# First-layer weights split at the beginning for all four experts; the last two tiles' value products on VectorE; output matmuls behind the next sums for four tiles

## The chip, the cores and the metric

One core of one Trainium2 chip runs the whole kernel. The time is the device time of one execution in microseconds (us). The kernel is a fixed program: each engine (TensorE or PE, VectorE or DVE, ScalarE or ACT, GpSimd or POOL, SyncE or SP) has its own list of instructions and executes it in order; the engines wait for one another by semaphores.

## The reference

A vision tower of one layer over 64 images: 12544 tokens of 192 values. All is float32.

```python
tokens = einsum('npd,hd->nph', patches, W) + b                # 64 x 196 tokens
# attention; q, k, v of one token are cut into 12 heads, and the einsum runs over heads:
def _sdpa_over_heads(q, k, v):
    s = einsum('bnqd,bnkd->bnqk', q, k) / sqrt(8)             # 12 x 12 scores for each token
    return einsum('bnqk,bnkd->bnqd', softmax(s), v)
y = (o1 - lam_full * o2) * (1.0 - LAMBDA_INIT)                # two subheads share v
h = tokens + y @ W_out.T                                      # input of the attention: layernorm(tokens)
# experts; input layernorm(h); each token goes to the best of four
expert = argmax(softmax(x @ gate_w + gate_b - gate_center))
out = h + gelu(x @ w1[expert] + b1[expert]) @ w2[expert] + b2[expert]
```

The attention mixes the 12 heads of one token, not tokens: it is elementwise work, with 12 x 12 scores and 12 x 12 x 16 value products a token.

## The kernel before

**Preparation** (`prepare`) loads weights, folds the gate into them and ends with all engines waiting for one another. SP also issues the first two groups of patches (`load_patches`) and, between them, the raw first-layer weights of experts 0 and 1 (`load_raw`).

**Attention** (`attend`) goes over 98 tiles of 128 tokens, in groups of 7 (14 groups). It is a software pipeline written out in full: in step s an engine does stage X of tile s - X_AT, and the order of the stages within a step is the order in the function of that engine. Stages, with their lags: patches times weights (0), standard deviation on POOL (1, for a pair of tiles), normalised tile by ScalarE (2), transposes and projections to q, k and v on TensorE (3), scores on VectorE (4, lines 627 and 656, with the maximum for a pair), probabilities (6), value products on POOL (7), sums (8), output (8), ScalarE's pass over the output (9), gate (10), choice (11), place (12), scatter of a token's row to its expert's region in DRAM by POOL (19).

The value products of a tile are 12 x 12 x 16 = 2304 products a token, in two instructions (1536 and 768 columns, line 800), of the weights of a pair (`weight`, the sum of the two subheads' probabilities, line 791) and v. TensorE then adds the 12 products of each output by 18 transposing matmuls that accumulate in PSUM (`p_yT`, line 487); ScalarE copies the result (`yT`, line 589); TensorE multiplies by the output weights and adds the tile's input (`p_o`, lines 524 and 526); ScalarE makes the mean, copies the row and squares it (lines 567, 570, 583). For the last tile of a group POOL makes the gate's values (lines 771 to 829), VectorE the choice and the places.

**Splitting the first-layer weights.** For each expert VectorE splits w1 into an upper part (a mask, line 614) and the rest (a subtraction, line 617), and SP stores both parts to DRAM (`store_part`). Only two buffers serve four experts: experts 0 and 1 are split in step 4; SP then stores them, loads experts 2 and 3 into the same buffers, and goes on with copies of the second-layer weights (lines 426 to 429). Experts 2 and 3 are split in step 105, at the end:

```python
SPLIT_IN = {4: (0, 1), N // 128 + 7: (2, 3)}
```

and SP stores them behind the last patches. In step 4 the split stands ahead of VectorE's first scores.

**Experts** (`experts`): when all rows are scattered and a table of tiles is made from the counts (lines 747 to 766), 36 tiles of 384 rows of one expert each are loaded, normalised, multiplied by both layers and scattered to the output. TensorE is busy nearly all that time. In what follows S95 stands for the sums of tile 95, O95 for its output matmuls; tiles 96 and 97 are the last pair, tile 97 ends the last group.

## Time and profile before

| | |
|---|---|
| median of 3 runs | 1241.64 us (1241.33 to 1243.53) |
| the profiled execution | 1240.77 us; span of its instructions 1238.8 us |
| busy share of the span | PE 91%, DVE 73%, POOL 71%, ACT 51% |
| mean granted clock of PE | 0.974 of full speed |
| attention, with the preparation | 0 to about 780 us |
| experts | about 780 to 1238.8 us |

The profile is one execution, recorded by the hardware profiler. It lists each instruction with its start and length on its engine, and what ended the idle time ahead of it. The chain that ended last is followed back from the last instruction: at each step to what released it, or to the instruction before it on its engine; the page sums it by line. In attention DVE and POOL are both busy nearly all the time; from about 690 us on the pipeline drains.

### The profile page before, as it was taken

The numbers are of one execution on the slowest core, as the hardware profiler recorded it, in microseconds if no ns is written. First come the engines' busy times: TensorE is split into PE (matmuls) and PEld (weight loads), VectorE is DVE, ScalarE is ACT, GpSimd is POOL, SyncE is SP. The second block draws the span as 40 slices with busy tenths as digits, with TensorE's granted clock in tenths as the row PEclk, the third lists the DMA queues.
The fourth block names the chain that finished last, engine by engine and source line by source line (L and its number), as shares of the span: only waits on it lengthen the run. The fifth ranks groups of instructions, "written<-read, shape, count | busy, mean of one in ns | idle before, by whom it ended". The sixth has DMA issues, their size and how long they took to land.

```text
span 1238.8 us, 24056 instructions
## 1 busy us (share of the span) xinstructions
PE 1125.1 (91%) x7728; PEld 1097.4 (89%) x7728; DVE 902.0 (73%) x1261; ACT 632.1 (51%) x2007; POOL 874.1 (71%) x851
## 2 busy tenths in 40 slices
PE   4789999999999999999999964299999999999995
PEld 3689999999999999999999963299999999999995
DVE  2699999999999999999999994244444444444441
ACT  0557666666666666666666641133343343333431
POOL 1177899999999999999999998335444454454452
PEclk9999999999999999999999987599999999999998
DMA  9872022031120220202200003777777777777770
GB/s 267 248 149 90 5 103 103 17 104 50 67 106 15 107 103 15 106 26 91 105 16 14 14 17 132 244 236 240 236 243 261 257 241 256 259 242 251 256 244 4
DMA packets 72209, 171.64 MB, mean 139 GB/s; under 512 B 23774, under 2 KB 45610, under 8 KB 67520
## 3 DMA queue, kind: packets, MB, share of 16 engines
q1 hardware_dynamic: 62240, 151.07, 37.5%
q0 software_dynamic: 9888, 19.54, 4.5%
q8 instruction: 45, 0.74, 0.3%
q14 instruction: 36, 0.29, 0.1%
HBM read 142.64 MB, written 31.68 MB: 141 GB/s over the span
## 4 chain that ended last, share of the span: by engine, by line
POOL 52%; PE 36%; issue 4%; DVE 2%; DMA 1%; ACT 1%; POOLq 0%; SPq 0%; DVEq 0%; ACTq 0%
POOL at_av_prod L800 34%; PE experts_p_oe L1096 17%; PE experts_p_he L1083 15%; POOL rows L814 8%; POOL at_weight L791 3%; POOL at_rstd L773 3%; PE experts_p_te L1072 2%; POOL at_rstd_h L773 2%; PE at_p_h L468 1%; DVE at_qk_prod L627 1%; POOL at_veps L771 1%; POOL at_shift L784 1%; DVE at_score L656 1%; DMA rows<-at_rows,at_slot 1%; PE at_p_yT L487 0%
## 5 line engine op out<-in xcount | busy, mean ns | idle before, releaser
L800 POOL TENSOR_TENSOR at_av_prod<-at_weight,at_qv 128x1536 f32<-128x1536 f32 x196 | 442.1, 2277 | 3.9
L627 DVE TENSOR_TENSOR at_qk_prod<-at_qv,at_p_qkv 128x2304 f32<-128x2304 f32 x98 | 249.9, 2550 | 14.8 <-ACT at_qv L604 9.4
L656 DVE TENSOR_REDUCE at_score<-at_qk_prod 128x288 f32<-128x2304 f32 x98 | 249.7, 2548 | 1.3
L1057 ACT ACTIVATE experts_hT<-experts_p_he,w 128x384 f32<-128x384 f32 x216 | 125.7, 582 | 231.4 <-PE experts_p_he L1083 226.7
L991 POOL DMA_INDIRECT out<-experts_y_out,experts_token x108 | 109.7, 1016 | 186.1 <-DVE experts_y_out L1038 177.3
L487 PE MATMUL at_p_yT<-ident,at_av_prod 128*128 128x128 f32 x1764 | 212.3, 275 | 13.0 <-POOL at_av_prod L800 12.9
L468 PE MATMUL at_p_h<-WT,x_sb 128*128 128x196 f32 x1176 | 214.5, 333 | 4.3 <-PEq L132 2.9
L1096 PE MATMUL experts_p_oe<-w,experts_hT 128*128 128x192 f32 x1296 | 216.6, 326 | 0.0
L487 PEld LDWEIGHTS at_p_yT<-ident,at_av_prod 128*128 128x128 f32 x1764 | 197.4, 143 | 14.7 <-POOL at_av_prod L800 14.7
L1096 PEld LDWEIGHTS experts_p_oe<-w,experts_hT 128*128 128x128 f32 x1296 | 209.8, 190 | 0.0
L1083 PE MATMUL experts_p_he<-experts_xn_part,w_part 128*128 128x384 f32 x1080 | 200.9, 344 | 1.8 <-DVE experts_xn_part L1026 1.8
L468 PEld LDWEIGHTS at_p_h<-WT,x_sb 128*128 128x128 f32 x1176 | 195.2, 193 | 5.0 <-issue 2.9
L1083 PEld LDWEIGHTS experts_p_he<-experts_xn_part,w_part 128*128 128x128 f32 x1080 | 190.3, 190 | 2.2 <-issue 2.2
L515 PE MATMUL at_p_qkv<-at_w_qkv,at_xT 128*128 128x288 f32 x980 | 153.3, 303 | 27.1 <-DVE at_qk_prod L627 24.8
L515 PEld LDWEIGHTS at_p_qkv<-at_w_qkv,at_xT 128*128 128x128 f32 x980 | 132.7, 188 | 38.0 <-issue 36.1
L1038 DVE TENSOR_TENSOR experts_y_out<-experts_p_oe,experts_h1b 128x192 f32<-128x192 f32 x108 | 38.7, 358 | 128.3 <-PE experts_p_oe L1096 128.3
L814 POOL DMA_INDIRECT rows<-at_rows,at_slot x98 | 103.0, 1051 | 18.0 <-issue 12.2
L1012 DVE TENSOR_SCALAR experts_xn_e<-experts_x_in,experts_mv_e,experts_rstd_e 128x256 f32<-128x256 f32 x108 | 41.0, 437 | 69.0 <-POOL experts_rstd_e L974 69.0
L524 PE MATMUL at_p_o<-WoT,at_yT 128*128 128x196 f32 x392 | 81.6, 330 | 2.0 <-ACT at_yT L589 1.8
L552 ACT COPY at_h_sb<-at_p_h 128x196 f32<-128x196 f32 x98 | 31.4, 321 | 94.0 <-PE at_p_h L470 91.4
L979 POOL TENSOR_TENSOR experts_h1b<-experts_x_in,w 128x576 f32<-128x576 f32 x36 | 46.5, 1293 | 33.9 <-DMA out<-experts_y_out,experts_token 33.9
L541 ACT CAST at_xT<-at_p_xT 128x256 fp32r<-128x256 f32 x98 | 36.5, 373 | 64.4 <-PE at_p_xT L458 64.4
(143 smaller groups left out, 1500.6 us busy)
## 6 DMA issues: line engine op xcount, KB each, us to landing
w_part<-w_part SPq DMA_DIRECT2D x36, 1536.0 KB, 6.5
x_sb<-xT SPq DMA_DIRECT2D x84, 448.0 KB
w<-w_rows SPq DMA_DIRECT2D x36, 675.0 KB, 3.9
experts_x_in<-rows SPq DMA_DIRECT2D x36, 288.0 KB, 3.3
experts_x_in<-rows SPq DMA_DIRECT2D x36, 103.5 KB, 3.1
w_part<-at_w_high SPq DMA_DIRECT2D x4, 768.0 KB, 4.7
w_part<-w SPq DMA_DIRECT2D x4, 768.0 KB, 6.4
w_rows<-w SPq DMA_DIRECT2D x4, 576.0 KB, 12.7
```

The costliest lines, as they stand in the source:

```text
L468: nc.tensor.matmul(p_h[:, 0:DG], x_sb[t.half][:, k, t.slot * 128:(t.slot + 1) * 128], c["WT"][:, k, :], start=k == 0, stop=False)
L487: mm = nc.tensor.matmul(p_yT[:, k, 0:128], av_prod[t.two][:, at:at + 128], c["ident"][:], is_transpose=True, start=n == 0, stop=n == piece ...
L515: mm = nc.tensor.matmul(p_qkv[:, half, 0:QKV_HALF], xT[:, xp, :], w_qkv[wp][:, k, half * QKV_HALF:(half + 1) * QKV_HALF], start=n == 0, st ...
L524: mm = nc.tensor.matmul(p_o[:, 0:DG], yT[:, k, :], c["WoT"][:, k, :], start=k == 0, stop=False)
L627: nc.vector.tensor_tensor(qk_prod[:], q.broadcast_to([128, HEADS, HEADS, DV]), k, ALU.mult).then_inc(qk_done, 1)
L656: nc.vector.reduce_sum(score[t.parity][:, t.two * HEADS:(t.two + 1) * HEADS] .rearrange("p h k s -> p (h k s)"), qk_prod[:].rearrange("p ( ...
L800: last = nc.gpsimd.tensor_tensor(piece.rearrange("p (k h d) -> p k h d", k=HEADS, h=h1 - h0), w[:, :, h0:h1].broadcast_to(shape), v.unsque ...
L814: nc.gpsimd.indirect_dma_start(dram["rows"][0:ALL_ROWS, :], bass.IndirectOffsetOnAxis(ap=slot[t.half][:, t.slot:t.slot + 1], axis=0), rows ...
L991: nc.gpsimd.indirect_dma_start(out, bass.IndirectOffsetOnAxis(ap=token[u][:, i:i + 1], axis=0), y_out[u][:, i, :], None, bounds_check=N - ...
L1057: nc.scalar.activation(hT[:, m, :], p_h[(KH * u + m) % 4][:, 0:TILE], ACT.Gelu, bias=b1[u][:, m:m + 1]).then_inc(gelu_done, 1)
L1083: mm = nc.tensor.matmul(p_h[(KH * u + m) % 4][:, 0:TILE], w1_part[u][:, wp, k, m * 128:(m + 1) * 128], xn_part[u][xp][:, k, :], start=n == ...
L1096: mm = nc.tensor.matmul(p_o[(SLOTS * u + i) % 2][:, 0:D], hT[:, k, i * 128:(i + 1) * 128], w2[u][:, k, :], start=k == 0, stop=k == KH - 1)
```

## The change

Three edits.

1. All four experts' w1 are split in step 4. Experts 2 and 3 get their own buffers in a new tensor, `area`, that the value products and the rows use later; so the first value product (tile 0, on POOL) first waits until all four stores have landed. SP loads all four raw weights ahead of the second group of patches; one store of 1536 KB takes the place of two of 768 KB. Nothing of it stands at the end any more.
2. The value products of tiles 96 and 97, and the weights of that pair, are made by VectorE: the weights into PSUM (`weight_v`, in `p_e`), the products into tensors that are free by then (`qk_prod`, and the patch buffer 0). POOL doesn't make them.
3. For tiles 94 to 97 the output matmuls stand one step later, behind the sums of the next tile. The sums of tiles 95 and 97 go to `p_xT` (which the transposes no longer use), those of 96 to `p_yT`, so that the sums of tile 96 need not wait for the copy of tile 95.

```diff
-    SPLIT_IN = {4: (0, 1), N // 128 + 7: (2, 3)}
+    SPLIT_IN = {4: range(E)}
...
+    BY_VECTOR = (N // 128 - 2, N // 128 - 1)
+    TAIL = N // 128 - 4
...
+        def sums_in(t):
+            return p_xT if t.tile > TAIL and t.two else p_yT
...
-            for e in range(2):
-                store_part(e)
-                sp.wait_ge(w_stored, 32 * (e + 1))
-                load_raw(sp, c, a, e, e + 2)
+            for e in range(E):
                 sp.wait_ge(w_low, e + 1)
+                sp.dma_start(dram["w1_part"][e], c["w1_split"][e]).then_inc(w_stored, 16)
...
-                    pe.wait_ge(av_done, t.tile + 1)
-                    wait(pe, yt_copied, t.tile)
+                    if t.tile in BY_VECTOR:
+                        pe.wait_ge(value_done, BY_VECTOR.index(t.tile) + 1)
+                    else:
+                        pe.wait_ge(av_done, t.tile + 1)
+                    wait(pe, yt_copied, t.tile if t.tile <= TAIL else t.tile - 1)
...
                     mm.then_inc(yt_done, 1)
+                output(At(i, u, OUT_AT + 1), True)
                 t = At(i, u, PLACE_AT)
...
+            def output(t, behind):
+                if not t.there or (t.tile >= TAIL) != behind:
+                    return
+                pe.wait_ge(yt_copied, t.tile + 1)
+                wait(pe, h1_done, t.tile)
...
+                t = At(i, u, AV_AT)
+                if t.there and t.tile in BY_VECTOR:
+                    if not t.two:
+                        dve.wait_ge(prob_done, t.pair + 1)
+                        nc.vector.tensor_tensor(weight_v, prob[t.parity][:, :, :, 0], prob[t.parity][:, :, :, 1],
+                                                ALU.add).then_inc(weight_v_done, 1)
+                        dve.wait_ge(weight_v_done, 1)
...
+                    for at, h0, h1 in ((0, 0, HA), (HEADS * DA, HA, HEADS)):
...
+                        last = nc.vector.tensor_tensor(
+                            piece.rearrange("p (k h d) -> p k h d", k=HEADS, h=h1 - h0),
+                            w[:, :, h0:h1].broadcast_to(shape), v.unsqueeze(2).broadcast_to(shape), ALU.mult)
+                    last.then_inc(value_done, 1)
...
                 t = At(i, u, AV_AT)
-                if t.there:
+                if t.there and t.tile not in BY_VECTOR:
+                    if t.tile == 0:
+                        pool.wait_ge(w_stored, 16 * E)
```

TensorE before, from the places of group 12 (`at_p_rank`) on; `at_h0_sb10` to `at_h0_sb13` in an output's third matmul belong to tiles 94 to 97:

```order
L502 MATMUL at_p_rank<-at_chosen_b,ones_b 128x4 x7
L524 MATMUL at_p_o<-WoT,at_yT 128x196 x2
L526 MATMUL at_p_o<-at_h0_sb10,ident 128x196
L487 MATMUL at_p_yT<-ident,at_av_prod1 128x128 x18
L524 MATMUL at_p_o<-WoT,at_yT 128x196 x2
L526 MATMUL at_p_o<-at_h0_sb11,ident 128x196
L487 MATMUL at_p_yT<-ident,at_av_prod0 128x128 x18
L524 MATMUL at_p_o<-WoT,at_yT 128x196 x2
L526 MATMUL at_p_o<-at_h0_sb12,ident 128x196
L487 MATMUL at_p_yT<-ident,at_av_prod1 128x128 x18
L524 MATMUL at_p_o<-WoT,at_yT 128x196 x2
L526 MATMUL at_p_o<-at_h0_sb13,ident 128x196
```

and now:

```order
L515 MATMUL at_p_rank<-at_chosen_b,ones_b 128x4 x7
L499 MATMUL at_p_xT<-ident,area 128x128 x18
L543 MATMUL at_p_o<-WoT,at_yT 128x196 x2
L545 MATMUL at_p_o<-at_h0_sb10,ident 128x196
L499 MATMUL at_p_yT<-ident,at_qk_prod 128x128 x18
L543 MATMUL at_p_o<-WoT,at_yT 128x196 x2
L545 MATMUL at_p_o<-at_h0_sb11,ident 128x196
L499 MATMUL at_p_xT<-ident,x_sb0 128x128 x18
L543 MATMUL at_p_o<-WoT,at_yT 128x196 x2
L545 MATMUL at_p_o<-at_h0_sb12,ident 128x196
L543 MATMUL at_p_o<-WoT,at_yT 128x196 x2
L545 MATMUL at_p_o<-at_h0_sb13,ident 128x196
```

O94 to O96 now each stand behind the sums of the next tile.

VectorE before, from the probabilities of the last pair to the choice of the last group:

```order
L649 TENSOR_TENSOR at_prob0<-at_score0,at_p_e 128x576
L719 TENSOR_REDUCE at_slot0<-at_place_c 128x7
L614 TENSOR_SCALAR at_w1_high0<-w1_0 128x1536
L617 TENSOR_TENSOR w1_0<-w1_0,at_w1_high0 128x1536
L614 TENSOR_SCALAR at_w1_high1<-w1_1 128x1536
L617 TENSOR_TENSOR w1_1<-w1_1,at_w1_high1 128x1536
L682 TENSOR_REDUCE at_p_e<-at_gate_sb 128x7
```

and now:

```order
L668 TENSOR_TENSOR at_prob0<-at_score0,at_p_e 128x576
L756 TENSOR_REDUCE at_slot0<-at_place_c 128x7
L697 TENSOR_TENSOR at_p_e<-at_prob0 128x288
L705 TENSOR_TENSOR at_qk_prod<-at_p_e,at_qv5 128x1536
L705 TENSOR_TENSOR at_qk_prod<-at_p_e,at_qv5 128x768
L705 TENSOR_TENSOR x_sb0<-at_p_e,at_qv6 128x1536
L705 TENSOR_TENSOR x_sb0<-at_p_e,at_qv6 128x768
L719 TENSOR_REDUCE at_p_e<-at_gate_sb 128x7
```

The two splits are gone; the weights and four pieces of value products stand in their place.

SP before, from the raw weights on (`x_sb1` is the second group of patches, `w1_part` the store):

```order
L862 DMA w1_0<-w1 128x768
L862 DMA w1_0<-w1 64x768 x2
L862 DMA w1_1<-w1 128x768
L862 DMA w1_1<-w1 64x768 x2
L257 DMA x_sb1<-xT 128x896 x6
L132 UNCONDITIONAL_BRANCH
L408 UNCONDITIONAL_BRANCH
L413 DMA rows<-at_pad 128x591 x3
L417 DMA w1_part<-at_w1_high0 128x1536
L418 DMA w1_part<-w1_0 128x1536
L862 DMA w1_0<-w1 128x768
L862 DMA w1_0<-w1 64x768 x2
```

and now, from the third expert on (the first two stand ahead as before):

```order
L904 DMA area<-w1 128x768
L904 DMA area<-w1 64x768 x2
L904 DMA area<-w1 128x768
L904 DMA area<-w1 64x768 x2
L257 DMA x_sb1<-xT 128x896 x6
L132 UNCONDITIONAL_BRANCH
L425 UNCONDITIONAL_BRANCH
L430 DMA rows<-at_pad 128x591 x3
L434 DMA w1_part<-w1_0 128x3072
L434 DMA w1_part<-w1_1 128x3072
L434 DMA w1_part<-area 128x3072 x2
```

The raw weights of experts 2 and 3 now stand ahead of the second group of patches, the stores follow one another, and the copies of the second-layer weights come right behind.

## Rows read from the trace of the kernel before

**Rows 1.** The page, chain that ended last, by line.

```profile
POOL at_av_prod L800 34%; PE experts_p_oe L1096 17%; PE experts_p_he L1083 15%; POOL rows L814 8%; POOL at_weight L791 3%; POOL at_rstd L773 3%; PE experts_p_te L1072 2%; POOL at_rstd_h L773 2%; PE at_p_h L468 1%; DVE at_qk_prod L627 1%; POOL at_veps L771 1%; POOL at_shift L784 1%; DVE at_score L656 1%; DMA rows<-at_rows,at_slot 1%; PE at_p_yT L487 0%
```

**Rows 2.** The chain in order of time at the end of attention: start us, us, what.

```profile
762.78 0.38 ACT at_yT L589
763.20 0.93 PE at_p_o L524 x4
...
764.50 0.42 ACT at_unread L567 x2
...
765.87 0.22 POOL at_veps_h L771
```

**Rows 3.** Timeline of POOL there: start, us, engine, line, instruction [idle before <-releaser].

```profile
746.18 1.41 POOL L791 TENSOR_TENSOR at_weight<-at_prob 128x288 f32<-128x288 f32 x1
747.67 6.57 POOL L800 TENSOR_TENSOR at_av_prod<-at_weight,at_qv 128x1536 f32<-128x1536 f32 x2
...
756.04 4.46 POOL L800 TENSOR_TENSOR at_av_prod<-at_weight,at_qv 128x1536 f32<-128x1536 f32 x2
```

**Rows 4.** Timeline of DVE there.

```profile
744.32 0.95 DVE L614 TENSOR_SCALAR at_w_high<-w 128x1536 int32<-128x1536 int32 x1
745.31 1.76 DVE L617 TENSOR_TENSOR w<-w,at_w_high 128x1536 f32<-128x1536 f32 x1
746.98 1.42 DVE L614 TENSOR_SCALAR at_w_high<-w 128x1536 int32<-128x1536 int32 x1
748.44 4.38 DVE L617 TENSOR_TENSOR w<-w,at_w_high 128x1536 f32<-128x1536 f32 x1
```

**Rows 5.** Timeline of PE there.

```profile
738.66 4.10 PE L487 MATMUL at_p_yT<-ident,at_av_prod 128*128 128x128 f32 x18 [4.45 <-POOL at_av_prod L800]
...
744.51 2.13 PE L487 MATMUL at_p_yT<-ident,at_av_prod 128*128 128x128 f32 x18
```

**Rows 6.** The page, costliest groups, line 627.

```profile
L627 DVE TENSOR_TENSOR at_qk_prod<-at_qv,at_p_qkv 128x2304 f32<-128x2304 f32 x98 | 249.9, 2550 | 14.8 <-ACT at_qv L604 9.4
```

**Rows 7.** The chain in order of time, first sums and output.

```profile
72.30 1.97 PE at_p_yT L487 x18
...
75.58 0.66 PE at_p_o L524 x4
76.24 0.33 PE at_p_o L526 x2
```

**Rows 8.** Timeline of POOL at the beginning.

```profile
35.32 0.19 POOL L771 TENSOR_SCALAR at_veps<-at_squares 128x2 f32<-128x2 f32 x1 [7.32 <-ACT at_unread L575]
35.60 0.73 POOL L773 TENSOR_TENSOR at_rstd<-at_veps,at_neg_half 128x2 f32<-128x2 f32 x1
36.40 0.20 POOL L784 TENSOR_TENSOR at_shift<-at_neg_mean,at_rstd 128x2 f32<-128x2 f32 x1
...
61.43 0.67 POOL L791 TENSOR_TENSOR at_weight<-at_prob 128x288 f32<-128x288 f32 x1 [6.15 <-DVE at_prob L649]
...
146.25 0.67 POOL L791 TENSOR_TENSOR at_weight<-at_prob 128x288 f32<-128x288 f32 x1 [3.78 <-DVE at_prob L649]
```

**Rows 9.** Timeline of DVE, first multiply of tile 0.

```profile
44.63 2.56 DVE L627 TENSOR_TENSOR at_qk_prod<-at_qv,at_p_qkv 128x2304 f32<-128x2304 f32 x1 [9.40 <-ACT at_qv L604]
```

**Rows 10.** Timeline at the beginning, ScalarE's first normalisation.

```profile
38.14 0.48 ACT L595 ACTIVATE at_xn<-at_h_sb,at_shift,at_rstd 128x128 f32<-128x128 f32 x1
```

**Rows 11.** Timeline at the beginning, raw weight loads on SP's queue.

```profile
14.04 3.64 SPq L862 DMA_DIRECT2D w<-w  x6
...
41.05 1.49 SPq L862 DMA_DIRECT2D w<-w  x3
```

**Rows 12.** Waits of SP: engine, line, waited for, us, times, longest.

```profile
SPq L132 <- PEq L132: 5.7, 1, 5.7
```

**Rows 13.** Busy time by stretch: length, five engines (instructions), PE clock, DMA share, GB/s.

```profile
35.00:40.00 5.00, 2.86 (x20) 2.54 (x19) 0.24 (x1) 2.49 (x10) 1.11 (x3) 1.00 1.01 388
55.00:60.00 5.00, 3.19 (x22) 2.95 (x21) 4.89 (x6) 3.60 (x12) 0.20 (x2) 1.00 1.07 161
```

More of the change, by code:

```diff
@@ L303, in attend @@
         weight = sb("weight", [128, 2 * HEADS, HEADS])
-        av_prod = [sb(f"av_prod{i}", [128, HEADS * D]) for i in range(2)]
+        av_prod = [c["area"][:, i * HEADS * D:(i + 1) * HEADS * D] for i in range(2)]
         xT = sb("xT", [128, 3, 128], F32R)
@@ L307, in attend @@
         yT = sb("yT", [128, 2, 128])
-        rows = [sb(f"rows{i}", [128, GT, ROW]) for i in range(2)]
+        at = 2 * HEADS * D
+        rows = [c["area"][:, at + i * GT * ROW:at + (i + 1) * GT * ROW].rearrange("p (j d) -> p j d", j=GT)
+                for i in range(2)]
         neg_mean_h = sb("neg_mean_h", [128, 1])
@@ L321, in attend @@
         number = sb("number_f", [128, GT])
-        w1_high = [sb(f"w1_high{i}", [128, 2, HID]) for i in range(2)]
         pad = sb("pad", [128, SLOTS, ROW])
@@ L432, in _ @@
                 load_patches(sp, c, a, g % 2, g * GTOK)
-            for e in range(2, E):
-                store_part(e)
             sp.wait_ge(table_done, 3)
@@ L518, in step @@
                     mm.then_inc(qkv_done, 1)
-                t = At(i, u, OUT_AT)
-                if t.there:
-                    pe.wait_ge(yt_copied, t.tile + 1)
-                    wait(pe, h1_done, t.tile)
-                    for k in range(2):
-                        mm = nc.tensor.matmul(p_o[:, 0:DG], yT[:, k, :], c["WoT"][:, k, :],
-                                              start=k == 0, stop=False)
-                    mm = nc.tensor.matmul(p_o[:, 0:DG], c["ident"][:], h0_sb[t.u][:], start=False, stop=True)
-                    mm.then_inc(out_done, 1)
+                output(At(i, u, OUT_AT), False)
+            def output(t, behind):
[3 more added lines that the diff above has]
+                wait(pe, h1_done, t.tile)
+                for k in range(2):
+                    mm = nc.tensor.matmul(p_o[:, 0:DG], yT[:, k, :], c["WoT"][:, k, :],
+                                          start=k == 0, stop=False)
+                mm = nc.tensor.matmul(p_o[:, 0:DG], c["ident"][:], h0_sb[t.u][:], start=False, stop=True)
+                mm.then_inc(out_done, 1)
             loop(pe, step)
@@ L793, in step @@
                         pool.wait_ge(weight_done, t.pair + 1)
+                if t.there and t.tile not in BY_VECTOR:
                     wait(pool, yt_done, t.tile - 1)
@@ L1144, in build @@
         }
+        at = 2 * 2 * HID
+        c["w1_split"] = [c["w1"][u][:] for u in range(2)] + [
+            c["area"][:, u * at:(u + 1) * at].rearrange("p (n k f) -> p n k f", n=2, k=2) for u in range(2)]
         passed = ctx.enter_context(nc.semaphore("passed"))
```

46 lines of the change are left out of this document (27 added, 19 removed).

## The prediction

> S, O, H and V of a tile: its 18 sum transposes on TensorE, its output matmuls, ScalarE's three passes over its result, its value products.
>
> **What bounds the kernel now.** First the page's chain of waits [rows 1]: POOL's value products hold 34% of the span, the experts' matmuls 17% and 15%, and these the change leaves alone. Then the end of the chain in attention. V97, POOL's last, ends at 756.04 + 4.46 = 760.50 [rows 3]. Then come S97, ScalarE's copy at 762.78, O97 at 763.20, H97 at 764.50 and, at 765.87, the gate's first instruction [rows 2]. Behind it stand the last choice, nine scatters, the table and the first expert, all untouched: I take them to move as one piece, so what the gate gains the end gains. Last the start: POOL waits for VectorE's probabilities at 61.43 (6.15 us) and for the last time at 146.25 (3.78 us) [rows 8]. Until then VectorE paces, so a delay of its first multiply, at 44.63 [rows 9], reaches the end in full.
>
> **Tail: the second splits go.** VectorE runs two splits at 744.32 to 752.82 [rows 4], beside POOL's weight sum and V96 [rows 3], and each slows the other. The weight sum takes 1.41 us where it took 0.67 early on [rows 8]; V96 takes 6.57 where V97 takes 4.46; the second subtraction 4.38, the first 1.76. The order explains this: the weight sum, wanted at 746.18, ends 0.5 us after the subtraction that ran to 745.31 + 1.76 = 747.07; the mask wanted at 746.98 lasts past the weight sum's end; the next subtraction lasts past V96's first piece. They alternate, each waiting for one whole instruction of the other. The removal alone would give back 0.74 + 2.11 = 2.9 us; the next part makes this moot.
>
> **Tail: V96 and V97 on VectorE.** POOL loses the weight sum and two V; it is left with scatters, through by about 753, before the gate needs it. VectorE can begin where the split did, 744.32. Its weight sum is new: 288 elements with two SBUF inputs, written to PSUM. From below it is a short 0.2 us operation (the shift's length, [rows 8]), from above POOL's 0.67; I take 0.5, between them. A V is 2304 products with one SBUF and one PSUM input, as line 627's: 2.55 us [rows 6], with a second instruction's overhead 2.65. If the broadcast operand cost as on POOL it would be 4.46. So V96 is there at 744.32 + 0.5 + 2.65 = 747.5 and V97 at 750.1, against 754.24 and 760.50.
>
> **Tail: output behind the next sums.** From tile 94 on, TensorE issues S(t+1) before O(t). Sums alternate between two PSUM tensors, so S need not wait for the copy. Before, O94 ran in the gap between S94's end (738.66 + 4.10 = 742.8) and S95 (744.51) [rows 5]; now it queues behind S95. Back to back an S takes 1.97 and an O 0.66 + 0.33 = 0.99 [rows 7]. So:
> S95 from 744.5 to 746.5, O94 to 747.5, S96 (V96 at 747.5) to 749.5, O95 to 750.5, S97 (V97 at 750.1) to 752.5. O96, with hand-over to ScalarE 1.30 (763.20 to 764.50), ends at 753.8. H96 stands ahead of the copy of tile 97 in ScalarE's order: at most 1.37 (764.50 to 765.87), 755.1. Copy and hand-over 0.42: 755.5. O97 1.30: 756.8. H97 1.37: the gate starts at 758.2, 7.7 us earlier than 765.87.
> With the old order and the new V the same rows give S95 to 746.5, copy and O95 to 748.2, S96 to 750.2, copy and O96 to 751.9, S97 to 753.9, then 0.42 + 1.30 + 1.37: 757.0. So this edit costs about 1 us: it takes O94 out of a gap and puts H96 in front of the last copy. S94, after 4.45 us of idle, took 4.10 us where S95 takes 2.13 [rows 5]: by its length the lower clock, 1.2 instead of 2.4 GHz. Without O94 in the gap S95 could still be slow: 0 to +2.0 us; I take 0, as S94 and the rank matmuls keep TensorE at work past 742.8.
>
> **Start: four splits instead of two.** The first two end at 44.63 - 9.40 = 35.23 [rows 9]. Two more of 0.95 + 1.76 [rows 4] end at 40.7, inside the gap of 9.40, so VectorE itself loses nothing. But POOL makes the first pair's standard deviation at 35.32, 35.60 and 36.40 [rows 8], now beside these splits, and ScalarE wants its last result at 38.14 [rows 10]. By the alternation seen in the tail the three operations each wait for one instruction: the first until the mask ends at 36.2, 36.4; the subtraction then to 38.1, the second to 38.9; the next mask to 39.8, the third to 40.0. ScalarE starts at 40.0: +1.8 us, through to the end. If tiny operations slip in, 0; if VectorE keeps POOL out until 40.7, 40.7 + 1.3 - 38.14 = +3.8. I take 1.8, the one that [rows 3, 4] show.
> The Trainium skill ("SBUF — State Buffer", "SBUF: two separate sides") says that VectorE and GpSimd share one pair of ports as an exclusive lock, held for a whole instruction, by VectorE where it has two SBUF inputs or a 2-port mode. The trace agrees in the 1.41, 6.57 and 4.38. By that rule the start costs the 1.8 us and the new V, with one SBUF input, cost POOL nothing.
>
> **Start: queues.** SP issues six more loads, 3.64 us [rows 11], ahead of the second patch group; it waited 5.7 us at the end of the preparation [rows 12], so 2.0 are spare. They bring 1.57 MB forward, 4 us at the 388 GB/s of [rows 13]; SP issues them by 21.3 and VectorE wants them at 35.2 and 38, and the patch group behind them is wanted only with tile 7. I take nothing.
> POOL's first weight sum (61.43) now waits until all stores have landed. Before, expert 0's store was done at 41.05 [rows 11], with the transfers full: 388 GB/s [rows 13]. By then the changed kernel has moved as much, only raw weights (2 x 0.79 MB) in place of that store (1.57 MB). Four stores, 6.3 MB, remain: at 388 GB/s 16 us, done at 58 with landing. That is before 61.43 + 1.8; and S0 starts only at 72.3 [rows 7], 5.7 after V0's end (61.43 + 0.7 + 4.46 = 66.6), so stores up to 67 cost nothing. The w2 copies now share that time.
>
> **Sum.** -7.7 + 1.8 = -5.9 us. The profiled run took 1240.77 us (span 1238.8 and 2.0 around it): 1234.9. The median is 0.9 higher: 1241.64 - 5.9 = 1235.7.
>
> **Rivals.**
> 1. No price at the start: the three small POOL operations slip between. For it: they hold two columns. Against: the weight sum in [rows 3] waited. 1241.64 - 7.7 = 1233.9.
> 2. The tail gives less, or the start costs more: S95 at the low clock (+2.0) gives 1237.7; POOL kept out until the splits end (+2.0) 1237.7; both 1239.7. If V ran at POOL's 4.46, V97 would come at 753.7, and S97, next, 3.2 us late: 1238.9.
> 3. Slower: the stores come in late. They share the transfers with the w2 copies, which in [rows 13] fill the engines at 161 GB/s: 2.8 MB (4 x 0.69) take 17 us. If a store only lands after these, all stores are in at 58 + 17 = 75; V0 ends at 80.2, and S0, in front of the projection of tile 5 on TensorE, is 80.2 - 74.1 = 6.1 us late: the whole gain, 1241.8. From 76 on the kernel is slower; at 80, 1247. Against it: the stores are issued first, by the same queue.
> The Trainium skill ("DMA: Bandwidth & Descriptors", "Queues, rings and completion order") says that each DMA engine takes a ring's descriptors in order, though writes may finish out of order. By that rule the stores keep their 58; no run here shows the order yet.
> 4. The gate isn't what the end waits for: the nine scatters run behind it whatever happens, but POOL could have begun them earlier only if the code were reordered, which it isn't. So a gain of 0 has little for it.
>
> **Chances.** Forecast 0.56 (1235.7, own range 1234.5 to 1237); rival 1 0.20; rival 2 0.13; rival 3 0.08; rival 4 0.03. About 0.2% (2.5 us) is what a measurement of this kernel can tell: faster means under 1239.2. That holds for the forecast, rival 1 and most of rival 2: 0.85. Within 0.2%: rest of rival 2, some of rival 3, rival 4: 0.08. Slower: 0.07. The range goes from 1232.0 (rival 1 with a V that comes 2 us sooner still) to 1239.7 (both prices of rival 2); outside it lies rival 3.
>
> **What would show it.** ScalarE's first normalisation at 40.0 instead of 38.14, VectorE's first tile at 46.4; the two POOL operations behind the first long. All stores landed near 58 and POOL's first weight sum not idle beyond VectorE's probabilities. In the tail, counted from the last pair's probabilities: V96 3.2 and V97 5.8 us later, the gate 13.9 later (21.6 before). From the gate to the end, the same length as before. A first V at 70 or later, or a gate less than 5 us nearer, makes the prediction wrong.

## The result, and the profile after

The changed kernel takes 1237.81 us (median of 14 runs, 1236.78 to 1240.62), the kernel before in the same runs 1242.45 (14 runs, 1239.9 to 1245.89): a ratio of 0.9965, 95% interval 0.9955 to 0.9975, or 4.35 us less (3.1 to 5.6). 5.9 were forecast.

The profiled execution of after took 1237.77 us with a span of 1236.0, 2.8 less than the span before. That is less than the timed gain, because the execution profiled of before (1240.77) was itself 1.7 us under the median of the kernel before, while that of after lies at its median. The two traces say where the difference arises, and it is not where the sum had it: the start lost 4.8 us instead of 1.8, the tail gained 6.1 to 6.4 instead of 7.7.

The chain that ended last has the same links as before [rows 1]; the profile page of after gives its chain by line:

```profile
POOL area L841 34%; PE experts_p_oe L1138 17%; PE experts_p_he L1125 15%; POOL rows L855 8%; POOL at_rstd L810 3%; POOL at_weight L831 3%; PE experts_p_te L1114 2%; POOL at_rstd_h L810 2%; PE at_p_h L477 1%; POOL at_shift L821 1%; POOL at_veps L808 1%; DVE at_qk_prod L646 1%; DVE at_score L675 1%; DMA rows<-area,at_slot 0%; PE at_p_xT L499 0%
```

**The start.** The timeline of after, first POOL (answering [rows 8]), then DVE with the two added splits (area) and the first multiply [rows 9], ScalarE's first normalisation [rows 10] and PE. Columns: start us, length us, engine, line, instruction, and in brackets the idle time ahead of it and what ended it.

```profile
35.16 1.01 POOL L808 TENSOR_SCALAR at_veps<-at_squares 128x2 f32<-128x2 f32 x1 [7.14 <-ACT at_unread L594]
36.25 2.57 POOL L810 TENSOR_TENSOR at_rstd<-at_veps,at_neg_half 128x2 f32<-128x2 f32 x1
38.89 1.73 POOL L821 TENSOR_TENSOR at_shift<-at_neg_mean,at_rstd 128x2 f32<-128x2 f32 x1
...
66.32 0.67 POOL L831 TENSOR_TENSOR at_weight<-at_prob 128x288 f32<-128x288 f32 x1 [6.22 <-DVE at_prob L668]
...
35.16 0.95 DVE L633 TENSOR_SCALAR area<-area 128x1536 int32<-128x1536 int32 x1
36.15 1.76 DVE L636 TENSOR_TENSOR area<-area 128x1536 f32<-128x1536 f32 x1
37.83 0.95 DVE L633 TENSOR_SCALAR area<-area 128x1536 int32<-128x1536 int32 x1
38.81 1.76 DVE L636 TENSOR_TENSOR area<-area 128x1536 f32<-128x1536 f32 x1
49.47 2.55 DVE L646 TENSOR_TENSOR at_qk_prod<-at_qv,at_p_qkv 128x2304 f32<-128x2304 f32 x1 [8.90 <-ACT at_qv L623]
...
40.66 0.49 ACT L614 ACTIVATE at_xn<-at_h_sb,at_shift,at_rstd 128x128 f32<-128x128 f32 x1 [2.59 <-POOL at_shift L821]
...
41.59 0.69 PE L467 MATMUL at_p_xT<-ident,at_xn 128*128 128x128 f32 x2 [4.84 <-ACT at_xn L616]
42.07 4.13 PE L477 MATMUL at_p_h<-WT,x_sb 128*128 128x196 f32 x12
```

POOL's three operations on two columns took 0.19, 0.73 and 0.20 us before; now each ends just after one of VectorE's instructions: the first behind the mask that ends at 36.11, the third behind the last subtraction, which ends at 40.57. The second, begun at 36.25, waits through the subtraction and the mask that follows it. VectorE's four take the 0.95 and 1.76 of an undisturbed split: here it never waits. So ScalarE starts at 40.66, 2.52 us later than before.

The second half is in the last two rows. TensorE, waiting for that normalisation, stood idle for 4.84 us where it had stood 2.14, and then tile 3's twelve patch matmuls took 4.13 us. In the kernel before they took 2.15, at a granted clock of 1.00:

```profile
39.05 0.44 PE L458 MATMUL at_p_xT<-ident,at_xn 128*128 128x128 f32 x2 [2.14 <-ACT at_xn L597]
39.33 2.15 PE L468 MATMUL at_p_h<-WT,x_sb 128*128 128x196 f32 x12
```

The busy time by stretch shows the clock in after; in a row stand the stretch, its length, busy us of PE, PEld, DVE, ACT and POOL with their instructions, PE's granted clock, the DMA share and GB/s:

```profile
38.00:40.00 2.00, 0.00 (x0) 0.00 (x0) 1.97 (x2) 0.07 (x1) 1.92 (x2) 1.00 1.03 400
40.00:42.00 2.00, 0.41 (x2) 0.41 (x3) 0.57 (x1) 0.88 (x2) 0.62 (x1) 0.54 1.16 434
42.00:44.00 2.00, 2.00 (x8) 2.00 (x7) 0.00 (x0) 0.37 (x1) 0.00 (x0) 0.50 0.96 393
```

The granted clock fell to half, 1.2 instead of 2.4 GHz, while TensorE was idle, and those matmuls ran at it. VectorE's first multiply came at 49.47: 4.84 us late, 2.52 by POOL and the other 2.32 by the clock. That the delay reaches the end in full holds: POOL's first weight sum is at 66.32 (before 61.43), and waits for the probabilities, not for the stores.

**The tail.** DVE's weight sum and value products, then PE's sums and outputs, then POOL's gate (before: 765.87, [rows 2]):

```profile
748.70 0.66 DVE L697 TENSOR_TENSOR at_p_e<-at_prob 128x288 f32<-128x288 f32 x1
749.39 2.62 DVE L705 TENSOR_TENSOR at_qk_prod<-at_p_e,at_qv 128x1536 f32<-128x1536 f32 x2
751.93 2.61 DVE L705 TENSOR_TENSOR x_sb<-at_p_e,at_qv 128x1536 f32<-128x1536 f32 x2
...
743.32 3.81 PE L499 MATMUL at_p_yT<-ident,area 128*128 128x128 f32 x18 [4.45 <-POOL area L841]
749.08 3.15 PE L499 MATMUL at_p_xT<-ident,area 128*128 128x128 f32 x18 [1.61 <-POOL area L841]
752.02 1.51 PE L543 MATMUL at_p_o<-WoT,at_yT 128*128 128x196 f32 x4
753.76 2.13 PE L499 MATMUL at_p_yT<-ident,at_qk_prod 128*128 128x128 f32 x18
761.47 0.93 PE L543 MATMUL at_p_o<-WoT,at_yT 128*128 128x196 f32 x4 [1.62 <-ACT at_yT L608]
...
764.13 0.21 POOL L808 TENSOR_SCALAR at_veps_h<-at_squares_h 128x7 f32<-128x7 f32 x1 [7.01 <-ACT at_unread L602]
```

The value products take what was expected. S95 is slow: 3.15 us where [rows 5] have 2.13. The granted clock, 1.00 from 747 to 749, fell during S95 (columns as above):

```profile
749.00:751.00 2.00, 1.93 (x14) 1.93 (x15) 1.97 (x2) 0.00 (x0) 1.55 (x5) 0.78 0.11 38
751.00:753.00 2.00, 2.00 (x10) 2.00 (x8) 2.00 (x3) 0.00 (x0) 1.70 (x2) 0.50 0.18 62
```

From then on TensorE paces, up to O97, which stands 1.62 us behind ScalarE's copy, and that copy behind H96. Counted from the last probabilities' end (748.66; before 744.31) the gate is there after 15.5 us, before after 21.6. Counted from POOL's weight sum of tiles 94 and 95 (738.07; before 733.40) it is 26.06, before 32.47. The second count is used below, as it begins ahead of all that the change touches in the tail.

So, by the traces: first multiply +4.84; from there to the weight sum of tiles 94 and 95 688.60 against 688.77; tail -6.41; gate to the experts' first instruction 25.78 against 25.94; the experts' stage 446.09 against 446.99. Together -2.8. The experts' stage, which no edit touches, takes between 445.2 and 448.2 us in the traces of the runs below, so its 0.9 is put down to none of them.

### The profile page after: what moved, and what is told of

The parts are those of the page before. It is cut to its first block, busy times and chain, and to the rows that moved or that the text cites. A ratio compares the mean times of both kernels' runs of the same rounds, so it can differ in the third digit from the quotient of the medians.

```text
span 1236.0 us, 24051 instructions
## 1 busy us (share of the span) xinstructions
PE 1124.9 (91%) x7728; PEld 1097.9 (89%) x7728; DVE 904.0 (73%) x1266; ACT 632.1 (51%) x2007; POOL 865.0 (70%) x846
## 4 chain that ended last, share of the span: by engine, by line
POOL 51%; PE 37%; issue 4%; DVE 2%; DMA 1%; ACT 1%; POOLq 0%; SPq 0%; DVEq 0%; ACTq 0%
POOL area L841 34%; PE experts_p_oe L1138 17%; PE experts_p_he L1125 15%; POOL rows L855 8%; POOL at_rstd L810 3%; POOL at_weight L831 3%; PE experts_p_te L1114 2%; POOL at_rstd_h L810 2%; PE at_p_h L477 1%; POOL at_shift L821 1%; POOL at_veps L808 1%; DVE at_qk_prod L646 1%; DVE at_score L675 1%; DMA rows<-area,at_slot 0%; PE at_p_xT L499 0%
## 5 line engine op out<-in xcount | busy, mean ns | idle before, releaser
L841 POOL TENSOR_TENSOR area<-at_weight,at_qv 128x1536 f32<-128x1536 f32 x192 | 431.0, 2267 | 3.8
L499 PE MATMUL at_p_yT<-ident,area 128*128 128x128 f32 x1710 | 204.1, 274 | 6.1 <-POOL area L841 6.0
L499 PEld LDWEIGHTS at_p_yT<-ident,area 128*128 128x128 f32 x1710 | 189.9, 141 | 7.2 <-POOL area L841 7.2
L855 POOL DMA_INDIRECT rows<-area,at_slot x98 | 102.4, 1045 | 17.8 <-issue 11.0
```

The costliest lines, as they stand in the source:

```text
L499: mm = nc.tensor.matmul(sums_in(t)[:, k, 0:128], values(t)[:, at:at + 128], c["ident"][:], is_transpose=True, start=n == 0, stop=n == piec ...
L841: last = nc.gpsimd.tensor_tensor(piece.rearrange("p (k h d) -> p k h d", k=HEADS, h=h1 - h0), w[:, :, h0:h1].broadcast_to(shape), v.unsque ...
L855: nc.gpsimd.indirect_dma_start(dram["rows"][0:ALL_ROWS, :], bass.IndirectOffsetOnAxis(ap=slot[t.half][:, t.slot:t.slot + 1], axis=0), rows ...
```

## The experiments

All times are set against the kernel before in the same runs; a ratio's interval is 0.0010 to 0.0018 wide to each side, 1.2 to 2.2 us, so steps of 1 or 2 us are read from the traces.

| kernel | first multiply | weight sum 94 to gate | ratio, 95% interval |
|---|---|---|---|
| before | 44.63 | 32.47 | 1 |
| after | 49.47 | 26.06 | 0.9965 (0.9955 to 0.9975) |
| 1 splits wait | 46.80 | 26.03 | 0.9935 (0.9922 to 0.9949) |
| 2 gap filled | 47.19 | 26.07 | 0.9948 (0.9935 to 0.9962) |
| 3 old order | 49.41 | 23.71 | 0.9946 (0.9932 to 0.9959) |
| 4 early splits only | 48.63 | 29.02 | 0.9990 (0.9979 to 1.0000) |
| 5 = 1 + gap filled | 44.97 | 26.08 | 0.9923 (0.9905 to 0.9941) |
| 6 before + gap filled | 44.43 | 32.46 | 0.9993 (0.9982 to 1.0005) |
| 7 = 1 + 3 | 44.86 | 23.96 | 0.9924 (0.9905 to 0.9942) |
| 8 = 1, behind from tile 95, copies ahead | 44.99 | 24.05 | 0.9919 (0.9902 to 0.9937) |
| 9 = 1, S95's gap filled | 47.08 | 24.66 | 0.9932 (0.9915 to 0.9948) |
| 10 = 8 + two buffers | 45.01 | 22.90 | 0.9936 (0.9923 to 0.9949) |
| 11 = 10, S94's gap filled | 49.20 | 22.94 | 0.9929 (0.9916 to 0.9942) |
| 12 after, V96 and V97 by POOL | 49.42 | 31.15 | 1.0021 (1.0010 to 1.0032) |

**1. The splits of experts 2 and 3 wait for the standard deviation.**

```diff
+                    if e == 2:
+                        dve.wait_ge(shift_done, 1)
                     high, low = c["w1_split"][e][:, 0], c["w1_split"][e][:, 1]
```

> The changed kernel, in which VectorE splits the weights of experts 2 and 3 only once GpSimd has made the first pair's standard deviation (a wait for its last small operation). Everything else as changed. Theory A (the start's whole price, +4.35 to +4.84 us between the two traces, comes from GpSimd's three small operations being kept out by these two splits, and the slow TensorE matmuls behind follow from the idle time that this made): ScalarE's first normalisation is back near 38.0 us, TensorE's patch matmuls of tile 3 back at 2.15 us, VectorE's first multiply near 44.6 instead of 49.47, and the whole time falls by 4.4 to 4.8 us, to 1233.0 to 1233.5. Theory B (the price sits in the transfers, which run full until 55 us, or in another place of the start): the first multiply stays above 47 and the time within 1 us of the changed kernel's 1237.8.

By the ratios the time is 3.7 us below after, by the trace the first multiply is 2.67 us earlier. POOL's middle operation is back at its old length, and VectorE's splits come behind it; but the first multiply is at 46.80, not 44.6. Timelines of POOL, PE and DVE, and the stretch in which the clock fell:

```profile
35.45 0.73 POOL L812 TENSOR_TENSOR at_rstd<-at_veps,at_neg_half 128x2 f32<-128x2 f32 x1
...
38.91 0.44 PE L467 MATMUL at_p_xT<-ident,at_xn 128*128 128x128 f32 x2 [2.15 <-ACT at_xn L616]
39.18 3.17 PE L477 MATMUL at_p_h<-WT,x_sb 128*128 128x196 f32 x12
43.51 2.74 PE L528 MATMUL at_p_qkv<-at_w_qkv,at_xT 128*128 128x288 f32 x10 [0.73 <-ACT at_xT L576]
...
46.80 2.56 DVE L648 TENSOR_TENSOR at_qk_prod<-at_qv,at_p_qkv 128x2304 f32<-128x2304 f32 x1 [4.89 <-ACT at_qv L623]
...
40.00:41.00 1.00, 1.00 (x6) 1.00 (x5) 0.97 (x2) 0.00 (x0) 0.00 (x0) 0.58 1.03 387
```

POOL's part of the price is gone (the transposes come at 38.91, earlier than the 39.05 of before), the clock's part is not: after a gap no longer than before's the clock fell all the same, inside the patch matmuls. Theory A was right on POOL and wrong that the long idle time is needed for the clock to fall.

**2. TensorE's gap in the start is filled, the splits still keep POOL out.**

```diff
+                    for n in range(FILL if t.tile == 0 else 0):
+                        nc.tensor.matmul(p_yT[:, 0, 0:128], c["ident"][:], c["ident"][:], is_transpose=True,
+                                         start=True, stop=True)
                     pe.wait_ge(xn_done, t.tile + 1)
```

with FILL = 36.

> The changed kernel with 36 extra transposes of the identity matrix on TensorE (into a PSUM tensor that is not yet in use) ahead of tile 0's first transposes, so that TensorE works through most of its 4.84 us idle time there. The splits still keep GpSimd out. Theory A (about half of the start's price is TensorE's lower clock after that idle time: tile 3's patch matmuls 4.13 instead of 2.15 us, 0.69 instead of 0.44 for the transposes): the granted clock from 40 to 46 us is 1.0 instead of 0.5, the patch matmuls take 2.15, VectorE's first multiply comes near 47.2 instead of 49.47 and the time falls by 2.0 to 2.4 us, to about 1235.6. Theory B (the patch matmuls were slow for another reason, such as the transfers into the memory that they read, full from 30 to 55 us): they still take about 4 us and the time stays at 1237.8, or gets worse by what the extra transposes run over.

Theory A holds: the time is 2.1 us below after by the ratios, and the first multiply 2.28 us earlier in the trace. The rows show PE's 36 extra transposes, then the patch matmuls at their short length, with the transfers as full as in after (374 to 460 GB/s in each us from 40 to 46):

```profile
37.15 4.09 PE L466 MATMUL at_p_yT<-ident 128*128 128x128 f32 x36
41.61 0.44 PE L471 MATMUL at_p_xT<-ident,at_xn 128*128 128x128 f32 x2 [0.37 <-ACT at_xn L620]
41.89 2.15 PE L481 MATMUL at_p_h<-WT,x_sb 128*128 128x196 f32 x12
```

**3. Output in its old place.** No output goes behind; VectorE's two products stay in the tensors where they were.

```diff
-    TAIL = N // 128 - 4
+    TAIL = N // 128
...
-        value_in = {TAIL + 2: qk_prod, TAIL + 3: x_sb[0][:].rearrange("p k n -> p (k n)")}
+        value_in = {N // 128 - 2: qk_prod, N // 128 - 1: x_sb[0][:].rearrange("p k n -> p (k n)")}
```

> The changed kernel with the output matmuls of the last four tiles back in their old place, behind the same tile's sums; VectorE still makes the last two tiles' value products, and the four early splits stay. Theory A (as the prediction priced it: output behind the next sums costs time, since it takes O94 out of the gap before S95, lets TensorE idle there and puts H96 ahead of the last copy): O94 runs at about 747.6, S95 takes 2.1 to 2.3 us instead of 3.15, the gate's first instruction comes at 761.2 to 762.7 by the changed kernel's clock instead of 764.13, and the time falls by 1.4 to 2.9 us, to about 1235.6. Theory B (the new order hides the copy and the output behind the next sums and gains 1 us or more): the time rises to 1239 or above.

Theory A holds. The edit that puts the output behind the next sums costs 2.35 us in the trace (26.06 against 23.71), and as much by the ratios. S95 now follows O94 in the gap; timelines of PE and POOL:

```profile
747.80 0.93 PE L543 MATMUL at_p_o<-WoT,at_yT 128*128 128x196 f32 x4
748.57 0.49 PE L545 MATMUL at_p_o<-at_h_sb,ident 128*128 128x196 f32 x2
749.57 2.19 PE L499 MATMUL at_p_yT<-ident,area 128*128 128x128 f32 x18 [0.50 <-POOL area L841]
...
762.25 0.21 POOL L808 TENSOR_SCALAR at_veps_h<-at_squares_h 128x7 f32<-128x7 f32 x1 [4.62 <-ACT at_unread L602]
```

**4. The early splits alone.**

```diff
-    BY_VECTOR = (N // 128 - 2, N // 128 - 1)
-    TAIL = N // 128 - 4
+    BY_VECTOR = ()
+    TAIL = N // 128
...
-        value_in = {TAIL + 2: qk_prod, TAIL + 3: x_sb[0][:].rearrange("p k n -> p (k n)")}
+        value_in = {}
```

> The changed kernel with edits two and three undone: GpSimd makes all value products, the output matmuls stand in their old place. What is left is the first edit: four splits at the beginning, none in the tail. Theory A (start price 4.4 to 4.8, and in the tail the weight sum and V96 lose 0.74 + 2.11 = 2.9 us of waiting for VectorE's splits): 1.5 to 1.9 us slower than the kernel before, about 1244.2. Theory B (the splits in the tail cost nothing that reached the end): slower by the full 4.4 to 4.8, about 1247. Theory C (the start costs only the predicted 1.8): faster by 1.1, about 1241.3.

In the trace the tail gives 32.47 - 29.02 = 3.45 us for the removed splits, a little more than the 2.9 of the sum. V96 has its undisturbed length again (before 6.57, [rows 3]):

```profile
749.73 0.69 POOL L831 TENSOR_TENSOR at_weight<-at_prob 128x288 f32<-128x288 f32 x1
750.49 4.46 POOL L841 TENSOR_TENSOR area<-at_weight,at_qv 128x1536 f32<-128x1536 f32 x2
```

The time did not follow theory A: 1.2 us less than before (0 to 2.6), not 1.5 to 1.9 more, which by itself would fit theory C, a start that costs the predicted 1.8. The trace speaks against C, with the first multiply at 48.63, though not cleanly: in this execution tile 1's patch matmuls took 4.10 us (2.26 in after) and brought POOL's first operation to 37.56, so part of the delay is not the splits'. After, 3 and 12, in which these took 2.26, have the first multiply at 49.41 to 49.47. Why the time of 4 is so low stays open; one profile shows one execution, and the clock differs between them.

**5. Both repairs of the start.** The edits of 1 and 2 together, FILL = 18.

> The changed kernel with both repairs of the start: VectorE splits the weights of experts 2 and 3 only behind the first pair's standard deviation, and 18 extra transposes of the identity fill most of TensorE's 2.15 us gap ahead of tile 0's first transposes. Theory A (the start's price of 4.84 us has two terms that add: GpSimd kept out 2.5, TensorE's lower clock 2.2 to 2.3): granted clock 1.0 from 40 to 46 us, patch matmuls of tile 3 at 2.15, VectorE's first multiply at 44.5 instead of 49.47, time 4.8 us below the changed kernel's, about 1233.0, a ratio of 0.9926. Theory B (the lower clock in this stretch comes from something other than TensorE's idle time, such as the transfers, full until 55 us): patch matmuls above 3 us, first multiply near 46.8, ratio 0.9935 or more.

Theory A holds: the ratio is 0.9923 against 0.9926 expected, the first multiply comes at 44.97, and the clock is full from 40 to 46 us. The two terms of the start add, and with both gone nothing is left but 0.34 us.

**6. The kernel before with the same 18 transposes.**

> The kernel before, with 18 extra transposes of the identity on TensorE ahead of tile 0's first transposes, and nothing else. Its profile showed the full clock in this stretch, with the same 2.14 us gap at which the clock fell when the splits only waited. Theory A (before does not lose the clock here): the time is the same as before, ratio 0.999 to 1.001. Theory B (whether the clock falls after this gap differs from execution to execution, also before, and the one profile caught a good one): faster by 1 to 2.3 us, ratio 0.998 to 0.9992.

The ratio is 0.9993, with 1 inside the interval: a gain of more than 2.2 us is excluded, a small one is not. The single times lean to theory B. Of the 17 executions of the kernel before timed beside this run, 10 took 1242.36 us or less and 7 took 1243.29 or more, and over the 7 the mean granted clock was 0.970 to 0.973, over the 10 it was 0.974 or 0.975 except for one (0.972). All 11 executions with the gap filled took 1242.63 or less. That the long ones lost their clock in this place is not shown, as none of them was profiled.

**7. Splits wait, old order.** The edits of 1 and 3.

> The changed kernel with the splits of experts 2 and 3 behind the first pair's standard deviation, and with the output matmuls of the last four tiles in their old place. Theory A (start and tail add): ratio to the kernel before 0.9965 - 0.0030 - 0.0019 = 0.9916, about 1231.8 us; first multiply at 46.8 or, where TensorE's clock does not fall, at 44.6. From the weight sum of tiles 94 and 95 to the gate 23.7 us instead of 26.1. Theory B (what is gained at the start is lost in front of the experts, or the old order's gain was chance): ratio 0.9935 or more.

Theory A holds on the whole: the tail takes 23.96, the first multiply comes at 44.86 with the clock up, and the ratio is 0.9924 against 0.9916 expected, 5 us below after.

**8. Behind only from tile 95, copies ahead.** The edit of 1, TAIL = N // 128 - 3, and ScalarE's copy of the sums of tiles 96 and 97 moved ahead of the three passes (sums_in takes p_xT for tile 96, p_yT for 95 and 97):

```diff
+                copy_sums(At(i, u, SUM_AT), True)
                 t = At(i, u, H1_AT)
...
+            def copy_sums(t, ahead):
+                if not t.there or (t.tile > TAIL) != ahead:
+                    return
+                act.wait_ge(yt_done, t.tile + 1)
+                wait(act, out_done, t.tile)
+                nc.scalar.copy(yT[:], sums_in(t)[:, :, 0:128]).then_inc(yt_copied, 1)
```

> As the kernel with the wait in the start, but output behind the next sums from tile 95 on instead of 94 (so that O94 stays in the gap ahead of S95), and ScalarE's copies of the sums of tiles 96 and 97 ahead of the three passes over the tile before. Theory A (the changed order loses by O94 out of the gap, by the low clock of S95 that this leaves, and by H96 ahead of the last copy; without these three it gains over the old order): S95 2.2 us instead of 3.15, from the weight sum of tiles 94 and 95 to the gate 22.7 to 23.3 us, against 26.1 in the changed kernel and 23.7 with the old order; ratio about 0.991. Theory B (TensorE's work in the tail is what counts, the order does not matter): 23.7 or more, no better than the old order.

S95 has its 2.13 us, but the tail takes 24.05, no better than the old order's: theory A failed on the gain. PE's O97 shows what took the place of the wait removed, H96 on the output's only PSUM tensor:

```profile
755.08 0.90 PE L543 MATMUL at_p_o<-WoT,at_yT 128*128 128x196 f32 x4 [1.14 <-ACT area L590]
```

**9. S95's gap filled, order as changed.** The edit of 1, and with FILL = {N // 128 - 3: 12}:

```diff
                 t = At(i, u, SUM_AT)
                 if t.there:
+                    if t.tile in FILL:
+                        pe.wait_ge(mean_done, N // 128)
+                        for n in range(FILL[t.tile]):
+                            nc.tensor.matmul(p_h[:, 0:128], c["ident"][:], c["ident"][:], is_transpose=True,
+                                             start=True, stop=True)
```

> The kernel with the wait in the start and the tail as changed (output behind the next sums from tile 94 on), with 12 extra transposes of the identity on TensorE between the rank matmuls behind S94 and S95. Theory A (about 1.7 us of the tail's shortfall is S95 and O94 at the lower clock after the 1.61 us gap that O94 left): S95 takes 2.0 to 2.2 us instead of 3.15, O94 1.0 to 1.3 instead of 1.95, and from the weight sum of tiles 94 and 95 to the gate it is 24.3 to 24.6 us instead of 26.1. Theory B (S95 is slow because S94 already ran at the lower clock after its 4.45 us gap, and a filled 1.61 us does not bring it back): S95 stays above 3 us and the gate at 26.1.

Theory A holds on the time, but for a few hundredths: 26.03 in run 1 falls to 24.66, and S95 and O94 are short (PE):

```profile
740.91 4.10 PE L503 MATMUL at_p_yT<-ident,area 128*128 128x128 f32 x18 [4.46 <-POOL area L847]
...
745.22 1.92 PE L493 MATMUL at_p_h<-ident 128*128 128x128 f32 x12
746.97 2.13 PE L503 MATMUL at_p_xT<-ident,area 128*128 128x128 f32 x18
748.94 0.83 PE L547 MATMUL at_p_o<-WoT,at_yT 128*128 128x196 f32 x4
...
757.64 0.93 PE L547 MATMUL at_p_o<-WoT,at_yT 128*128 128x196 f32 x4 [1.62 <-ACT at_yT L612]
```

Theory B is right on S94, which ran at the lower clock to its end (0.50 from 740 to 746), and wrong that the filled gap does not bring the clock back: it rose under the 12 transposes. In run 1, without them, it was still at 0.50 when S95 began. Two stretches of run 9, then one of run 1:

```profile
745.00:746.00 1.00, 1.00 (x19) 1.00 (x16) 0.60 (x5) 0.37 (x1) 1.00 (x2) 0.50 0.00 0
746.00:747.00 1.00, 1.00 (x11) 1.00 (x10) 1.00 (x3) 0.00 (x0) 0.83 (x2) 0.96 0.00 0
...
746.00:747.00 1.00, 0.23 (x1) 0.23 (x2) 1.00 (x4) 0.00 (x0) 0.83 (x2) 0.50 0.00 0
```

In after the clock had come back before S95 and fell again during it; from S95's start to S96's it took 4.68 there and 4.64 in run 1. So 1.4 us of what output behind the next sums costs is the clock. The rest, 24.66 less 23.71 to 23.96, is the order: O97 still stands 1.62 us behind the copy that H96 delays.

**10. As 8, with two buffers for the copies and the last output in p_h.**

```diff
-        yT = sb("yT", [128, 2, 128])
+        yT = [sb(f"yT{i}", [128, 2, 128]) for i in range(2)]
...
+        def out_in(t):
+            return p_o if t.tile < N // 128 - 1 else p_h
...
-                wait(act, out_done, t.tile)
+                wait(act, out_done, t.tile - 1 if ahead else t.tile)
```

> The kernel with the wait in the start, and in the tail: output behind the next sums from tile 95 on; ScalarE's copies of the sums of tiles 96 and 97 ahead of the passes over the tile before, into two buffers by turns, so that a copy no longer waits for the output before it; and the last tile's output in another PSUM tensor, so that O97 does not wait for H96. Theory A (what kept the variant from tile 95 on at 24.05 us, no better than the old order's 23.96, was O97 behind H96, and the copy behind O96): from the weight sum of tiles 94 and 95 to the gate 22.7 to 23.0 us, time 1.0 us below the variants with the wait, ratio about 0.991. Theory B (ScalarE's passes H95, H96, H97 one behind the other set the end): 23.8 or more.

The trace bears out theory A, with 22.90; the time (0.9936) does not show it, and is no better than that of 7 or 8. So 10 can't be called faster than these.

**11. As 10, with S94's gap filled:** the edit of 9 with FILL = {N // 128 - 4: 36}.

> The same, with 36 extra transposes of the identity on TensorE in its 4.45 us gap ahead of S94. Theory A (the lower clock of S94 holds up the rank matmuls behind it, and so the last choice's places, the last probabilities and V96 and V97 on VectorE): S94 takes 2.1 us instead of 4.1, the last probabilities come 1.0 to 1.5 us earlier after the weight sum of tiles 94 and 95 (10.17 in the kernel before, 9.85 in the changed one), and the gate after 21.5 to 22.0 us. Theory B (V95 by GpSimd, 10.95 us after that weight sum, holds S95 and all behind it): the probabilities come earlier, but the gate gains less than 0.5 us over the kernel without the extra transposes.

S94 takes 2.19 us (3.56 in 10) and the last probabilities come 8.76 us after the weight sum of tiles 94 and 95 (9.59 in 10). Nothing of it reaches the gate, which comes after 22.94: theory B's number. What holds the tail is V95, as theory B says, but by way of VectorE's weight sum, which runs next to it. V95 ends at 748.77; timelines of DVE and POOL:

```profile
747.32 1.78 DVE L714 TENSOR_TENSOR at_p_e<-at_prob 128x288 f32<-128x288 f32 x1
749.13 2.62 DVE L722 TENSOR_TENSOR at_qk_prod<-at_p_e,at_qv 128x1536 f32<-128x1536 f32 x2
...
744.30 4.47 POOL L858 TENSOR_TENSOR area<-at_weight,at_qv 128x1536 f32<-128x1536 f32 x2
```

It waits for POOL's product to end and takes 1.78 us; where V95 was done before (run 1, 746.71) it takes 0.47. Here POOL keeps VectorE out.

**12. The changed kernel with POOL making V96 and V97.**

```diff
-    BY_VECTOR = (N // 128 - 2, N // 128 - 1)
+    BY_VECTOR = ()
...
-        value_in = {TAIL + 2: qk_prod, TAIL + 3: x_sb[0][:].rearrange("p k n -> p (k n)")}
+        value_in = {}
```

> The changed kernel with edit two undone alone: GpSimd makes V96 and V97, the output matmuls of the last four tiles stand behind the next sums, four splits at the beginning. Theory A (output behind the next sums costs its 2.35 us whoever makes the value products, since H96 goes ahead of the last copy): from the weight sum of tiles 94 and 95 to the gate 31.0 to 31.5 us, against 29.0 with the old order and GpSimd's products; the time about 1.0 to 1.5 us above the kernel before, ratio 1.001. Theory B (with slow value products the order has room to hide, or gains, as it does not wait for the copy): 29.0 or less, ratio 0.999 or less.

Theory A holds: the tail takes 31.15, against 29.02 with the old order, so output behind the next sums costs 2.1 us here too, though S95 runs at the full clock (2.19 us). With POOL pacing, all of it is H96 ahead of the last copy and O96 behind S97: from S97's end at 763.86 to the gate it is 5.29 us, in run 4 it was 3.13 (763.46 to 766.59). PE's S97 and O97, and POOL's gate:

```profile
761.68 2.18 PE L499 MATMUL at_p_xT<-ident,area 128*128 128x128 f32 x18 [3.08 <-POOL area L841]
766.49 0.93 PE L543 MATMUL at_p_o<-WoT,at_yT 128*128 128x196 f32 x4 [1.62 <-ACT at_yT L608]
...
769.15 0.21 POOL L808 TENSOR_SCALAR at_veps_h<-at_squares_h 128x7 f32<-128x7 f32 x1 [2.56 <-ACT at_unread L602]
```

The time is 2.6 us above the kernel before, where 1.0 to 1.5 were expected. With 3 and 4 the tail of after divides as follows: removed splits -3.45, VectorE's products in the old order 29.02 - 23.71 = -5.31, output behind +2.35, in all -6.41.

## Why the prediction was right or wrong

The direction, and the time to 2.1 us (1235.7 against 1237.81), came out; -5.9 lies just outside the interval of the timed gain, 3.1 to 5.6 us. The time is inside the wide range (1232.0 to 1239.7), but outside the forecast's own of 1234.5 to 1237, and at the 1237.7 that rival 2 gives for either of its two prices. By the traces both prices were paid: 3.0 more at the start and 1.3 less gained in the tail, which would make it 1235.7 + 4.3 = 1240.0. That the timed median is 2.2 us below that is not explained by the prediction's mechanism, so the nearness of the number is partly luck.

- **Second splits go (2.9):** their removal alone gave 3.45 (run 4).
- **Value products on VectorE (2.65 each, weight sum 0.5):** right to 0.2 us in after. The two V took 2.62 and 2.61; the weight sum took 0.66 in after and 0.47 to 1.78 in the runs, by how long V95 still ran beside it.
- **Output behind the next sums (about +1.0), S95 at the low clock taken as 0 of 0 to 2.0:** this step failed. "S94 and the rank matmuls keep TensorE at work past 742.8" holds, but 1.61 us of gap were left behind them, and S95 and O94 ran mostly at 1.2 GHz, which cost 1.4 us (run 9). The order alone cost 0.7 to 0.95 at the full clock, close to the estimate. So the tail gave 15.5 us from the last probabilities instead of 13.9.
- **Start (+1.8):** this step failed, and is the larger miss. POOL is kept out for one instruction after another as foreseen, but the second operation waits through two of VectorE's, and the third ends at 40.62 instead of 40.0: +2.5 instead of +1.8. And the 2.3 us of the lower clock stand in no term of the sum, though the same gap-then-slow pattern was read from S94 for the tail. "VectorE's first tile at 46.4" was 49.47.
- **Rule on the shared ports.** The Trainium skill ("SBUF — State Buffer", "SBUF: two separate sides") has the pair go for a whole instruction to whichever of the two starts first, and the other blocks. The 1.01 and 1.73 of POOL and the 1.78 of VectorE in run 11 agree. The 2.57 doesn't fit it as read in the prediction: at the end of the subtraction POOL had been waiting since 36.25, and VectorE's next mask, begun at 37.83, went ahead; here the measurement decides.
- **Queues and stores (nothing):** right. SP waited 1.8 us at the end of the preparation (2.0 foreseen), POOL waited for no store. Rival 3 has no place: the transfers were full until 55 us (424 GB/s from 40 on), and S0 waited for nothing of it.
- **From the gate on the same:** -0.16 to the experts' first instruction; the experts' 0.9 is within their scatter.
- **Rivals.** Of the second, "S95 at low clock" is what happened in the tail, and its "POOL kept out" is partly so. The first (no start price) is refuted by POOL's rows; run 5, where the start costs only 0.34 us, shows what it would have been worth (0.9923).

What stays open is how often, over many executions, the start loses its clock, in the kernel before (run 6) as in after. The timed gain of after (4.35) less its tail (6.4) would leave an average start price near 2 us, the trace shows 4.8, and runs 1 and 5 give back 3.7 and 5.2 with about 2 us of uncertainty each. If the long executions of the kernel before lose their clock in this place, its average start is later than its profile shows, and the average price smaller than 4.8; that is argued, not shown.

The intervals of 1, 5 and 7 to 11 lie wholly below that of after. Of these, 7 has the splits' wait and the output in its old place: 0.9924, about 5 us below after. 5 and 8 are equal to it within what can be measured.

## What to carry to other kernels

Before moving work into an idle stretch of one engine, list the small operations that others run in it: a two-column operation on GpSimd that stands on the path can be late by a whole large VectorE instruction, or two. Price an added wait of TensorE twice, once for its length and once for the clock at which the work behind it may run. And where work is taken out of a gap in order to hide it, see what the gap then does to the next instruction, and which copy now stands behind which pass.
